# Third layer of an image-attention block: the second score pass with the whole relative-position bias in one 128-row operand

### What is the reference?

```python
scale = HD ** (-0.5)                       # 12 heads of 16
qkv = hidden_states.reshape(b, h * w, c) @ qkv_w.T + qkv_b
qkv = qkv.reshape(b, h * w, 3, NH, HD).transpose(2, 0, 3, 1, 4)
q, k, v = (qkv[0], qkv[1], qkv[2])
qr = q.reshape(b, NH, h, w, HD)
rel_h = jnp.einsum('bnhwc,hkc->bnhwk', qr, Rh)      # (query token, key row)
rel_w = jnp.einsum('bnhwc,wkc->bnhwk', qr, Rw)      # (query token, key column)
bias = (rel_h[..., :, None] + rel_w[..., None, :]).reshape(b, NH, h * w, h * w)
attn = jnp.einsum('bnqd,bnkd->bnqk', q, k) * scale + bias
attn = jax.nn.softmax(attn, axis=-1)
out = jnp.einsum('bnqk,bnkd->bnqd', attn, v)
out = out.transpose(0, 2, 1, 3).reshape(b, h, w, c)
return out @ proj_w.T + proj_b
```

### What was edited?

Only layer C's second pass changes in what it multiplies. It becomes one matmul per half tile, on 128 rows:

- rows 0 to 31 and 33 to 63 of the query operand hold the low and the high part of the horizontal bias, rows 0 and 32 the two parts of the negated maximum (the horizontal table is shifted so that its column 0 is zero, and these two rows are free);
- rows 64 to 111 are q as before;
- rows 112 to 127 are slots with the high and the low part of the vertical bias for 8 rows of the key image, enough for two key tiles. GpSimd refills them by DMA from `rl` (16 rows, 64 KB), four times per head, for one pair of key tiles at a time.
- Two query operands, `qs` and `qy`, serve the pairs of tiles in turn, so that one can be refilled while the other is read. `qy` is built by two DMAs per head from `qs` and `rl`, and gets the maxima by two more. A third new DMA writes the low rows over rows 1 to 31 of `qs`, once the first pass of the head has read them.
- The second pass has key operands of its own (`ks` 2 and 3), the first pass keeps 0 and 1; keys are therefore loaded twice per head.
- ScalarE copies the vertical bias once more per head, into `rl`. The matmuls on `rl` and `hot` are gone.

The core of the diff; names of semaphores and the rest of set-up are left out:

```diff
@@ -44,6 +44,7 @@
 MR = 2
 ROWS = ROW_M + MR
 BR = 6 * HD
+RLB = 3
 THREE = (3, 2, 1)
 NBUF = 4
 VW = HD + 1
@@ -72,7 +73,12 @@
 
 
 HEAD_IN = {"A": 16 * 2, "C": 16 * 3, "D": 16 * 2}
-MAX_IN = 16 * MR
+MAX_IN = {"A": 16 * MR, "C": 16 * (2 * MR + 3), "D": 16 * MR}
+KEY_ROWS = 8
+SLOT = POS + PARTS
+HOT = POS + W + 2 * KEY_ROWS
+ORDER_H = KEY_ROWS * (np.arange(H) % (H // KEY_ROWS)) + np.arange(H) // (H // KEY_ROWS)
+ROWS_IN = {"A": 16 * NBUF, "C": 16 * (NBUF + 8), "D": 16 * (NBUF + 8 + 8)}
 STORE_OUT = 16 * 3
 PARTS_OUT = 16 * 3
 COPIES = (((0, 0), (0, 2), (1, 1)), ((0, 0), (0, 1), (1, 2)))
@@ -97,14 +103,16 @@
     c["rot"] = rot
 
     tok = np.arange(N)
-    hot = np.concatenate([np.arange(H)[:, None] == tok[None, :] // W,
-                          np.arange(W)[:, None] == tok[None, :] % W]).astype(np.float32)
-    c["onehot"] = hot
+    column = np.arange(W)[:, None] == tok[None, :] % W
+    column_or_max = column | (np.arange(W)[:, None] == 0)
+    key_row = np.arange(KEY_ROWS)[:, None] == tok[None, :] // W % KEY_ROWS
+    c["onehot"] = np.concatenate([ORDER_H[:, None] == tok[None, :] // W, column, column_or_max,
+                                  key_row, key_row]).astype(np.float32)
 
     start = np.clip(np.arange(H) - WIN // 2, 0, H - WIN)
     seen = (np.arange(H)[:, None] >= start[None, :]) & (np.arange(H)[:, None] < start[None, :] + WIN)
     far = np.where(seen, 0.0, BIG).astype(np.float32)
-    c["far"] = np.concatenate([far[:, tok // W], far[:, tok % W]]).astype(np.float32)
+    c["far"] = np.concatenate([far[ORDER_H][:, tok // W], far[:, tok % W]]).astype(np.float32)
 
 
     sel = np.zeros((NT * HC, NT, CP), np.float32)
@@ -310,10 +319,10 @@
 
 
     m.vo = sb(ctx, "vo", [P, NT, NH * VW + VC - VW])
-    m.ks = [sb(ctx, f"ks{i}", [ROWS, N], F32R) for i in range(NBUF)]
+    m.ks = [sb(ctx, f"ks{i}", [P, N], F32R) for i in range(NBUF)]
 
     with ExitStack() as attn:
-        m.qs = [sb(attn, f"qs{i}", [ROWS, N], F32R) for i in range(NBUF)]
+        m.qs = [sb(attn, f"qs{i}", [P, N], F32R) for i in range(NBUF)]
         m.pt = [sb(attn, f"pt{i}", [P, N]) for i in range(PTB)]
         m.odd = [sb(attn, f"odd{i}", [64, HF]) for i in range(2)]
         sums = [sb(attn, f"os{i}", [P, HF]) for i in range(2)]
@@ -334,13 +343,16 @@
             m.rs = sb(first, "rs", [CP, N])
             m.xdtw = sb(first, "xdtw", [R, KD, CP])
             m.dtw = sb(first, "dtw", [R, KD, CP])
-            m.hot_in = sb(first, "hot_in", [POS, N])
+            m.hot_in = sb(first, "hot_in", [HOT, N])
             m.far_in = sb(first, "far_in", [POS, N])
+            m.hot = sb(first, "hot", [HOT, N], F32R)
+            m.far = sb(first, "far_rows", [POS, N], F32R)
             m.spread_in = sb(first, "spread_in", [CP, NG, P])
             m.rel_in = [sb(first, f"rel_in{i}", [BR, H, H]) for i in range(2)]
             m.rel_t = m.spread_in[:, 0:N // P, :].rearrange("p a (b c) -> p (a b) c", c=H)
         with ExitStack() as relative:
-            m.rl = [sb(relative, f"rl{i}", [WIDE, N], F32R) for i in range(NBUF)]
+            m.rl = [sb(relative, f"rl{i}", [WIDE, N], F32R) for i in range(RLB)]
+            m.qy = [sb(relative, f"qy{i}", [P, N], F32R) for i in range(2)]
             m.qb = [sb(relative, f"qb{i}", [BR, N], BF16) for i in range(NBUF)]
             m.part = [sb(relative, f"part{i}", [CP, 3, N], BF16) for i in range(NC)]
 
@@ -771,7 +780,7 @@
 
         h, i = divmod(n, steps)
         out = claim(("scores", n))
-        qs, ks = m.qs[h % NBUF], m.ks[h % NBUF]
+        qs, ks = m.qs[h % NBUF], m.ks[h % (2 if L == "C" else NBUF)]
         if i == 0:
             if L == "C":
                 pe.wait_ge(s.rq, 2 * h + 2)
@@ -804,25 +811,28 @@
 
 
         h, i = divmod(g, steps)
-        qs, ks = m.qs[h % NBUF], m.ks[h % NBUF]
+        qs, ks, rows = m.qs[h % NBUF], m.ks[h % NBUF], ROWS
         if i == 0:
-            pe.wait_ge(m.h.nm_in[h % 2], maxima_before(L) + MAX_IN * (h // 2 + 1))
+            pe.wait_ge(m.h.nm_in[h % 2], maxima_before(L) + MAX_IN[L] * (h // 2 + 1))
             if h == 0 and L == "A":
-                pe.wait_ge(m.ones_in, 16 * NBUF)
+                pe.wait_ge(m.rows_in, ROWS_IN[L])
+        if L == "C":
+            ks, rows = m.ks[2 + h % 2], P
+            if i // 2 % 2:
+                qs = m.qy[h % 2]
+            if i == 0:
+                pe.wait_ge(s.keys_in[h % 2], 16 * (h // 2 + 1))
+                pe.wait_ge(s.first_slots, 32 * (h + 1))
+            if i in (4, 6):
+                pe.wait_ge(s.next_slots, 16 * (2 * h + i // 2 - 1))
         for f in range(2):
             t, q0, nq = (2 * i + f, *queries[2 * i + f]) if L == "D" else (i, f * HF, HF)
             if g:
                 pe.wait_ge(s.pt, 2 * (g - 1) + f + 1)
             elif f == 0:
                 claim("weights")
-            last = nc.tensor.matmul(m.wps[:, f, 0:nq], ks[0:ROWS, t * P:(t + 1) * P],
-                                    qs[0:ROWS, q0:q0 + nq], start=True, stop=L != "C")
-            if L == "C":
-                if g == 0 and f == 0:
-                    pe.wait_ge(m.rest_zero, NBUF)
-                last = nc.tensor.matmul(m.wps[:, f, 0:nq], m.hot[:, t * P:(t + 1) * P],
-                                        m.rl[h % NBUF][:, q0:q0 + nq], start=False, stop=True)
-            last.then_inc(s.st_ps, 1)
+            nc.tensor.matmul(m.wps[:, f, 0:nq], ks[0:rows, t * P:(t + 1) * P],
+                             qs[0:rows, q0:q0 + nq], start=True, stop=True).then_inc(s.st_ps, 1)
 
     def seen_by(parity, f):
 
@@ -962,6 +972,8 @@
     def relative(h, axis):
 
         act.wait_ge(s.rq_ps, 2 * h + axis + 1)
+        if axis == 0:
+            nc.scalar.activation(m.rl[h % RLB][0:H, :], m.ring[0:H, slot[("relative", h, axis)], :], ACT.Copy)
         nc.scalar.activation(m.qs[h % NBUF][axis * H:(axis + 1) * H, :].rearrange("p (r c) -> p r c", r=H),
                              by_image(m.ring[0:H, slot[("relative", h, axis)], :], axis), ACT.Copy).then_inc(s.rq_hi, 1)
 
@@ -1105,9 +1117,8 @@
     def relative(h, axis):
 
         dve.wait_ge(s.rq_hi, 2 * h + axis + 1)
-        rows = slice(axis * H, (axis + 1) * H)
-        hi = m.qs[h % NBUF][rows, :].bitcast(F32).rearrange("p (r c) -> p r c", r=H)
-        lo = m.rl[h % NBUF][rows, :].rearrange("p (r c) -> p r c", r=H)
+        hi = m.qs[h % NBUF][axis * H:(axis + 1) * H, :].bitcast(F32).rearrange("p (r c) -> p r c", r=H)
+        lo = m.rl[h % RLB][(axis + 1) * H:(axis + 2) * H, :].rearrange("p (r c) -> p r c", r=H)
         nc.vector.tensor_tensor(lo, by_image(m.ring[0:H, slot[("relative", h, axis)], :], axis), hi,
                                 ALU.subtract).then_inc(s.rq, 1)
 
@@ -1210,6 +1221,12 @@
             outputs(g // steps - 1)
 
 
+def maximum_row(m, L, tile, r):
+
+    row = (H, 0)[r] if L == "C" else ROW_M + r
+    return tile[row:row + 1, :].bitcast(F32).rearrange("r (t n) -> r t n", t=NT)
+
+
 def collect(nc, eng, m, L, h):
 
     s = m.s[L]
@@ -1235,9 +1252,41 @@
 
 
 def attn_pool(nc, pool, m, L):
-
+    s = m.s[L]
+    steps = STEPS[L]
+
+    def key_rows(dst, h, f):
+
+        src = m.rl[h % RLB][f:2 * H:H // KEY_ROWS, :].bitcast(F32)
+        return pool.dma_start(dst[SLOT:P, :].bitcast(F32), src)
+
+    def first(h):
+
+        pool.wait_ge(s.rq, 2 * h + 1)
+        if h >= 1:
+            pool.wait_ge(s.first_slots, 32 * h)
+        if h >= 2:
+            pool.wait_ge(s.st_ps, 2 * steps * (h - 1))
+        key_rows(m.qs[h % NBUF], h, 0).then_inc(s.first_slots, 16)
+        key_rows(m.qy[h % 2], h, 1).then_inc(s.first_slots, 16)
+
+    if L == "C":
+        first(0)
     for h in range(NH):
-        collect(nc, pool, m, L, h)
+        if L == "C":
+            if h + 1 < NH:
+                first(h + 1)
+            pool.wait_ge(s.st_ps, 2 * (steps * h + 2))
+            key_rows(m.qs[h % NBUF], h, 2).then_inc(s.next_slots, 16)
+            if h:
+                collect(nc, pool, m, L, h - 1)
+            pool.wait_ge(s.st_ps, 2 * (steps * h + 4))
+            pool.wait_ge(s.next_slots, 16 * (2 * h + 1))
+            key_rows(m.qy[h % 2], h, 3).then_inc(s.next_slots, 16)
+        else:
+            collect(nc, pool, m, L, h)
+    if L == "C":
+        collect(nc, pool, m, L, NH - 1)
 
 
 def attn_sync(nc, sp, m, L, later=()):
@@ -1276,14 +1325,39 @@
             sp.dma_start(m.qb[u][:], m.qbd[:, rows, :]).then_inc(m.h.heads[u], 16)
         q, k = m.qs[u].bitcast(F32), m.ks[u].bitcast(F32)
         sp.dma_start(q[ROW_Q:ROW_M, :], m.qkd[0, :, rows, :]).then_inc(m.h.heads[u], 16)
-        sp.dma_start(k[ROW_Q:ROW_M, :], m.qkd[1, :, rows, :]).then_inc(m.h.heads[u], 16)
-
-    def maxima(h):
+        if L != "C":
+            sp.dma_start(k[ROW_Q:ROW_M, :], m.qkd[1, :, rows, :]).then_inc(m.h.heads[u], 16)
+        elif h < 2:
+            keys(h, m.ks[h]).then_inc(m.h.heads[u], 16)
+
+    def keys(h, tile):
+
+        return sp.dma_start(tile[ROW_Q:ROW_M, :].bitcast(F32), m.qkd[1, :, h * HD:(h + 1) * HD, :])
+
```

(107 more changed lines are left out.)

### Where does the old version spend its time?

How to read it: one execution, slowest core, us unless ns; L and a number is a source line. 1 busy time by engine, 2 the same in 40 slices (tenths; PEclk the granted TensorE clock), 3 DMA queues, 4 the chain that set the end, 5 groups by cost and what they waited for, 6 DMA issues and landing times.

```text
span 980.0 us, 12074 instructions; the slowest of 8 cores (971.6 to 980.0 us)
## 1 busy us (share of the span) xinstructions
PE 834.2 (85%) x4686; PEld 430.0 (44%) x4686; DVE 608.9 (62%) x579; ACT 422.6 (43%) x718; POOL 226.6 (23%) x197
## 2 busy tenths in 40 slices
PE   6779999999956576784788589999999999778898
PEld 2445555544323222222213356666666643433443
DVE  3776777732748898899965386666666604344542
ACT  1316776762235343343212315555546550235551
POOL 3000009300006476584621000111211111002231
PEclk8959999999985788796899759999999999969989
DMA  4361222000015455454541450101100002431201
GB/s 101 118 190 33 71 76 67 24 7 7 0 51 125 124 124 140 120 123 125 131 74 40 161 187 25 32 29 47 38 29 29 5 8 45 146 128 59 63 25 38
DMA packets 29160, 72.60 MB, mean 74 GB/s; under 512 B 7632, under 2 KB 10744, under 8 KB 29104
## 3 DMA queue, kind: packets, MB, share of 16 engines
q1 hardware_dynamic: 25008, 68.53, 25.3%
q0 software_dynamic: 3456, 1.68, 0.8%
q10 hardware_dynamic: 640, 1.62, 0.5%
HBM read 48.00 MB, written 18.87 MB: 68 GB/s over the span
## 4 chain that ended last, share of the span: by engine, by line
PE 32%; DMA 9%; DVE 5%; ACT 2%; issue 1%; POOL 1%; SPq 1%; ACTq 0%; DVEq 0%; POOLq 0%
PE ring L818 7%; PE ring L788 5%; PE px L848 5%; PE ring L823 4%; DMA oc<-os 3%; PE ring L765 3%; DMA ks<-qk_split 3%; PE px L857 2%; PE ring L732 1%; DVE mx L1126 1%; PE px L1394 1%; DMA dts<-dt_rows 1%; PE ring L675 1%; PE ring L725 1%; POOL dn L1231 1%
## 5 line engine op out<-in xcount | busy, mean ns | idle before, releaser
L1126 DVE TENSOR_REDUCE mx<-ring 128x1 f32<-128x1024 f32 (+1 forms) x240 | 265.5, 1139 | 134.9 <-PE ring L788 134.5
L991 ACT ACTIVATE pt<-ring 128x512 f32<-128x512 f32 (+1 forms) x480 | 249.8, 571 | 153.4 <-PE ring L818 86.2
L818 PE MATMUL ring<-qs,ks 114*128 114x512 f32 (+1 forms) x480 | 186.1, 433 | 13.1 <-DMA qs<-nm 7.0
L788 PE MATMUL ring<-ks,qs 112*128 112x512 f32 (+1 forms) x480 | 153.7, 436 | 24.5 <-issue 12.5
L1707 POOL TENSOR_TENSOR hc<-hs,crep 128x1024 f32<-128x1024 f32 x47 | 114.5, 2440 | 195.1 <-DVE hs L1655 188.8
L1380 PE MATMUL ring<-duh,spread 96*128 96x512 f32 x192 | 79.2, 548 | 74.0 <-DVE hs L1655 68.0
L788 PEld LDWEIGHTS ring<-ks,qs 112*128 112x128 f32 x480 | 93.9, 212 | 79.5 <-issue 37.3
L1655 DVE TENSOR_TENSOR_SCAN hs<-dts,ring 128x1024 f32<-128x1024 f32 x48 | 109.7, 2286 | 28.9 <-ACT dts L1536 26.7
L818 PEld LDWEIGHTS ring<-qs,ks 114*128 114x128 f32 x480 | 87.8, 194 | 88.5 <-ACT pt L991 61.9
L848 PE MATMUL px<-pt,vo 128*32 128x256 f32 x1536 | 103.6, 387 | 0.0
L1380 PEld LDWEIGHTS ring<-duh,spread 96*128 96x128 f32 x192 | 43.2, 244 | 133.7 <-DVE hs L1655 102.2
(11 more groups left out here) (179 smaller groups left out, 779.0 us busy)
## 6 DMA issues: line engine op xcount, KB each, us to landing
dts<-dt_rows SPq DMA_DIRECT2D x48, 512.0 KB
qk_split<-hi SPq DMA_DIRECT2D x24, 384.0 KB, 4.8
qs<-qk_split SPq DMA_DIRECT2D x36, 192.0 KB
ks<-qk_split SPq DMA_DIRECT2D x36, 192.0 KB
qk_split<-lo SPq DMA_DIRECT2D x12, 384.0 KB, 9.7
qb<-q_parts SPq DMA_DIRECT2D x12, 192.0 KB
dt_rows<-xn ACTq DMA_DIRECT2D x4, 384.0 KB, 3.0
q_parts<-part SPq DMA_DIRECT2D x2, 576.0 KB, 5.7
```

Source lines behind the costliest of these rows:

```text
L788: last = nc.tensor.matmul(out[:, f * HF:f * HF + nk], qs[0:ROW_M, t * P:(t + 1) * P], ks[0:ROW_M, k0:k0 + nk], start=True, stop=True)
L818: last = nc.tensor.matmul(m.wps[:, f, 0:nq], ks[0:ROWS, t * P:(t + 1) * P], qs[0:ROWS, q0:q0 + nq], start=True, stop=L != "C")
L991: nc.scalar.activation(m.pt[g % PTB][:, f * nq:(f + 1) * nq], m.wps[:, f, 0:nq], ACT.Exp, scale=1.0 if L == "C" else HD ** -0.5).then_inc( ...
L1126: nc.vector.tensor_reduce(out, ps, AX.X, ALU.max).then_inc(s.mx_used, 1)
```

### How long did it take before?

| what | value |
|---|---|
| time, median of 3 runs | 977.98 us (976.76 to 990.91) |
| the profiled execution | 981.83 us, span of its slowest core 980.0 us |
| spans of the 8 cores | 971.6 to 980.0 us |
| mean granted TensorE clock | 0.888 to 0.895 of full speed |
| TensorE (PE) busy | 834.2 us, 85% of the span |
| VectorE (DVE) busy | 608.9 us, 62% |
| ScalarE (ACT) busy | 422.6 us, 43% |
| GpSimd (POOL) busy | 226.6 us, 23% |
| matmuls of line 823 (second matmul on the bias) | 192 |

### Faster or slower?

Slower: a run takes 23.4% more time than it did.

The changed kernel takes 1209.5 us (median; 1205.6 to 1210.8) against 977.7 us: 1.234 times as long, with a 95% interval of 1.230 to 1.238. The forecast was 953 us.

What follows compares the result with a forecast made beforehand. TensorE was taken to bound layer C; 3.7 us per head gained, less a 1.4 us stall and delayed reductions, left 2.1 us, 25 us over 12 heads: 977.98 - 25 = 953 us, within 938 to 972 eight times in ten.

Steps and rivals of the forecast that it cites:

- the one that let the transfers fit: Layer C: a refill has some 5 us and lands in 1.8 to 3 us; copies into the other operand go out early.
- The strongest way to the other side: Layer C: refills and maxima queue behind 1 MB per head, 4 us wait each, near 1001 us; slower by over 2%: 0.08.
- The gain on TensorE: Layer C, second pass: two matmuls fewer in each of 96 steps, at most 44 us, 3.7 us per head.
- the handover of a PSUM slot: Layer C, around the bias matmuls: an added 1.0 us ScalarE copy stalls TensorE about 1.4 us per head.
- delayed reductions: Layer C, behind the handover stall: some delay of the reductions, 0.2 us per head.
- a head of 16.8 us: Layer C: a head's predicted length after a net gain of 2.1 us, from 18.9 us.
- The start of layer D: Between layers C and D: the start gains a few transfers off the path, at no cost.

### Why was the prediction wrong?

The prediction said 953 us, faster by 2.5%; the kernel took 1209.5 us, slower by 23%.

**The main cause: transfers that ran on one of sixteen DMA engines.** Per head the change copies 79 rows and twice 31 rows of 4 KB between operands. 79 and 31 are primes, and each such copy ran on one DMA engine: while TensorE stood still, the DMA share was 0.06, one sixteenth, at 27 GB/s. 564 KB at 27 GB/s are 21 us per head, more than the head itself had taken (18.9 us). The key load of the next head was issued behind them; it landed only 21 us after its issue, at the one engine's rate to the end, and TensorE waited 181 us for such loads in all. With the three copies issued as 64 + 15 and 16 + 15 rows, nothing else changed, the kernel took 1013.4 us: 196 of the 232 us. With only some of them split the time followed the bytes left on the one engine, 1086.5 us with 248 KB and 1109.8 us with 316 KB, one execution each.

The Trainium skill, "DMA: Bandwidth & Descriptors", section "Why a DMA increments its semaphore by 16 and not by 1", says that a transfer takes the largest number of engines up to 16 that divides the outermost dimension of both sides, with 127 partitions on one engine as an example. By that rule, the trace agrees: 79 and 31 rows moved at 27 GB/s, the rate of one engine, and rows taken as 3 times 16 at 81 GB/s, three times that rate.

**The same cause a second time, smaller.** The loads of q and k address their 48 rows as 3 times 16 and ran at 81 GB/s, at a DMA share of 0.21, about three of sixteen engines. Before the change they were addressed in the same way (a share of 0.18 to 0.23 for 7 us behind their issue) and cost nothing between 600 and 780 us, where TensorE waited for no transfer, since they were issued more than a head ahead. The change loads keys twice, the ones for the first pass only when the first pass before has ended, and puts refills beside them. With an array laid out so that the 48 rows are one dimension, the kernel with split copies fell from 1013.4 to 981.3 us. The two steps together are 228 of the 232 us. What the new layout would do to the kernel before the change was not tried.

**The step of the prediction that failed** is the one that let the transfers fit: a small transfer lands in 1.8 us and the larger refill may need 3, it said, and the copies into the other operand are issued most of a head ahead. It took its landing time from 16 KB transfers and never asked how the large ones divide. The strongest way to the other side that it named, refills and maxima queueing behind about 1 MB per head, came near in kind. It was mis-sized: 4 us of waiting per head against the 16.5 us that the 181 us make over eleven heads. It counted bytes and not the engines that carry them (and the bytes too low: 17.24 MB between 600 and 1,000 us are about 1.7 MB per head), and it named the wrong victim, since the key load waited. The refills were a small term: leaving out the later two of each head, with the copies already split, brought 13 us, and their wait almost vanished with the new layout.

**The gain on TensorE.** Two matmuls less per step were priced at up to 3.7 us per head. Of it 1.4 us were to be lost in the handover of a PSUM slot (the horizontal bias gets the slot only when ScalarE and VectorE have read the vertical one, and the added ScalarE copy of 1.0 us stands in between) and 0.2 us in delayed reductions: net 2.1 us, a head of 16.8 us. With all transfers spread and all work in place the handover wait measured 11.2 us over nine heads, 1.25 us each, so this term held. Still a plain head took 18.8 us against 18.9 us before. What the sum left out was the clock: behind that wait the granted clock stood at 0.50, as these stretches of 1 us of the kernel with all transfers spread show (length, TensorE busy, clock, DMA share, GB/s):

```profile
693.00:694.00 1.00, 0.12 (x1) 1.00 0.00 0
694.00:695.00 1.00, 0.63 (x12) 1.00 0.29 61
...
697.00:698.00 1.00, 1.00 (x10) 0.75 1.03 170
698.00:699.00 1.00, 1.00 (x12) 0.50 1.14 176
699.00:700.00 1.00, 1.00 (x6) 0.50 0.98 143
700.00:701.00 1.00, 1.00 (x3) 0.55 0.68 143
```

Before the change TensorE was busy 182.3 of the 183 us from 597 to 780 us at a clock of 0.99 to 1.00; here the clock is 0.93 from 600 to 760 us. Two of the eight heads between 597 and 748 us kept the full clock and show what its fall costs; the first of them and the head behind it (start and end, length, TensorE busy, clock, DMA share, GB/s):

```profile
597.18:615.04 17.86, 15.86 (x162) 1.00 0.44 97
615.04:633.87 18.83, 17.18 (x162) 0.91 0.42 92
```

So the fall costs about 0.9 us per head. The handover wait of 1.25 us stands in both kinds of head, so it does not decide by itself whether the clock falls. That the fall has to do with the gaps is read from the traces; no run changed a gap alone with the transfers spread.

At full clock the gain was 1.0 us per head, not 2.1. One reason is the delay of the reductions. In the full-clock head TensorE also waits for VectorE's maxima, in two places, 0.76 us in all; between 600 and 780 us of the kernel before it never waited for them:

```profile
606.99 0.73 PE L796 MATMUL ring<-ks,qs 112*128 112x512 f32 x2 [0.36 <-DVE mx L1138]
...
615.04 0.94 PE L775 MATMUL ring<-qb,relh 96*32 96x32 bf16 x31 [0.40 <-DVE mx L1138]
```

About 0.5 us per head stays unexplained. With the added copy made for three heads only and the later refills left out as well, a plain head took 17.0 us at clock 1.00, the handover wait fell to 3.0 us over nine heads, and the kernel took 969.9 us. That 17.0 lies near 16.8 is luck: this head is without the stall of 1.4 us, and the same sum without it gives 15.4 us.

**The start of layer D.** The prediction put the transfers that this start gains off the path, at no cost. They were on it. From the last exponential of layer C to the first of layer D 60.0 us passed before the change, and 64.1 to 66.1 us in the changed kernel and four of its variants, 64.8 us with all transfers spread (medians of the eight cores). The chain of waits there, before the change:

```profile
814.72 1.59 DMA oc<-os
...
817.49 1.96 PE ring L725 x16
819.45 1.90 PE ring L732 x4
```

and with all transfers spread:

```profile
801.24 3.62 DMA oc<-os
...
806.03 3.05 PE ring L735 x16
809.08 3.67 PE ring L742 x4
```

Two more transfers of 256 KB are in flight when the last outputs leave, and the last of these takes 2.0 us longer to land; the matmuls behind them ran at a granted clock of 0.61 and 0.50, where it was 1.00, and took 2.9 us longer. No run left the two transfers out, so that they are the cause is argued. In the kernel of 969.9 us layer C ended 22.9 us earlier than before (781.7 against 804.6 us) and the start of D took 6.1 us of it back (66.1 us). What else separates 969.9 from 953 us is not explained.

### What carries over to other kernels?

Before counting on a transfer to hide, look at the row counts of its two sides, not at its bytes alone. 64 + 15 rows in two transfers instead of 79 in one were worth 123 us here (1209.5 to 1086.5 us), the whole change was to give 25. A low DMA share is no sign that DMA has room: here a steady share of 0.06 or 0.21, at 27 or 81 GB/s, with an engine waiting, meant one or three engines at their limit. When work is taken off TensorE, the gaps that appear can cost twice, once as a wait and once as a lower clock behind it. A few transfers more at the border of two layers are not free either when outputs that the next layer waits for leave at the same time.

### What did the runs show of the hardware that was not expected?

- One DMA engine moves 27 GB/s between rows of 4 KB (4,096 bytes in about 150 ns), and the queue that issues onto it can be held: behind the copy of 79 rows three transfers in a row took 4.9 to 5.8 us at issue instead of 0.7 us.
- With loads whose rows form one dimension instead of 3 times 16 other traffic changed as well: refills by GpSimd, which were not touched, landed in 3.1 and 3.6 us instead of 2.6 and 4.7 us, the slow one sooner, the fast one a little later.
- With a gap of TensorE of 1.25 us per head the granted clock fell to 0.50 for about 3 us in six of eight heads, and stayed at 1.00 in the other two. The Trainium skill, "TensorE: Matmul & The Clock Gate", Part 1, says that a lack of activity throttles the array to 1.2 GHz and activity releases it; the traces show both levels, and the fall comes while TensorE is already busy again.
